# Expert tiles of a four-layer block: one weight offset for both products of a tile, read in groups of six

**Trace summary.** The page is one execution under the profiler, slowest core; times in us unless marked ns, Lnnn a source line. Parts: engine busy times, 40 slices in busy tenths (PEclk is TensorE's granted clock), DMA queues, the critical chain, the costliest instruction groups (busy, mean ns, idle before and its releaser), DMA issues. The chain is left out here.

```text
span 1132.4 us, 14451 instructions
## 1 busy us (share of the span) xinstructions
PE 786.1 (69%) x4731; PEld 580.3 (51%) x4731; DVE 511.3 (45%) x1166; ACT 290.3 (26%) x561; POOL 281.7 (25%) x360
## 2 busy tenths in 40 slices
PE   2187767673633999951268889888988770999990
PEld 1165546453632555530257777776767570565550
DVE  6746667675252223545444445444444215222332
ACT  1031314140001333420104333333334200333330
POOL 3201010101027103435502223232134206401205
PEclk9998888795656999985557666677678655999995
DMA  9500000000103334421644223224120012433433
GB/s 325 179 1 1 0 1 1 0 1 1 51 24 130 113 93 126 124 73 47 89 57 56 30 29 56 31 30 56 30 30 3 1 52 81 147 91 105 144 113 120
DMA packets 63247, 74.73 MB, mean 66 GB/s; under 512 B 9430, under 2 KB 57950, under 8 KB 62570
## 3 DMA queue, kind: packets, MB, share of 16 engines
q1 hardware_dynamic: 57034, 57.03, 20.7%
q0 software_dynamic: 6144, 16.79, 4.7%
HBM read 32.48 MB, written 28.57 MB: 54 GB/s over the span
## 5 line engine op out<-in xcount | busy, mean ns | idle before, releaser
L887 PE MATMUL bank<-f_wgu,f_xt 128*128 x368 | 135.5, 491 | 3.3 <-ACT f_xt L943 3.3
L1046 DVE TENSOR_TENSOR f_hid<-f_act_g,bank 128x176 f32<-128x176 f32 x92 | 31.0, 337 | 191.6 <-ACT f_act_g L950 191.6
L826 POOL DMA_INDIRECT f_back<-ys,f_slots x64 | 62.8, 982 | 194.6 <-DMA ys<-f_yout 157.7
L887 PEld LDWEIGHTS bank<-f_wgu,f_xt 128*128 128x128 f32 x368 | 63.3, 192 | 52.0 <-issue 32.7
L1343 POOL TENSOR_SCALAR_AFFINE_SELECT b_prob<-b_prob 128x512 f32<-128x512 f32 x60 | 38.1, 635 | 202.6 <-ACT b_prob L1633 202.6
L815 POOL DMA_INDIRECT xs<-xn,f_slots x64 | 62.8, 981 | 91.9 <-DVE f_lv L1032 39.6
L1633 ACT ACTIVATE b_prob<-bank 128x1024 f32<-128x1024 f32 x60 | 61.5, 1024 | 69.5 <-PE bank L1465 69.2
L1707 DVE COPY_PREDICATED bank<-b_later,bank 128x512 f32<-128x512 int32 x60 | 41.5, 691 | 75.0 <-PE bank L1436 62.5
L909 PE MATMUL bank<-f_wd,f_hT 48*128 x184 | 64.0, 428 | 0.0
L874 PE MATMUL bank<-ident_sb,f_xin 128*128 128x128 f32 x184 | 36.4, 280 | 36.8 <-DMA f_xin<-xs 36.8
L908 PE MATMUL bank<-f_wd,f_hT 128*128 x184 | 56.4, 388 | 2.6 <-issue 2.6
(11 more groups left out here) (302 smaller groups left out, 1792.1 us busy)
## 6 DMA issues: line engine op xcount, KB each, us to landing
f_xin<-xs SPq DMA_DIRECT2D x92, 128.0 KB, 2.2
ys<-f_yout SPq DMA_DIRECT2D x92, 128.0 KB, 1.7
xs<-f_zero SPq DMA_DIRECT2D x2, 2944.0 KB, 21.1
b_QS<-b_qh SPq DMA_DIRECT2D x32, 128.0 KB, 4.5
b_KS<-b_kh SPq DMA_DIRECT2D x32, 128.0 KB, 4.5
f_wgu<-in_wgu SPq DMA_DIRECT2D x2, 1408.0 KB, 8.5
x_tok<-in_x SPq DMA_DIRECT2D x4, 512.0 KB, 5.6
f_wd<-in_wd SPq DMA_DIRECT2D x2, 1024.0 KB, 5.3
```

Source lines behind the costliest of these rows:

```text
L826: pool.indirect_dma_start(back[:, n % GB, e], None, ys[h], bass.IndirectOffsetOnAxis(slots[:, h, e, i:i + 1], 0)).then_inc(got[n % GB], 16)
L887: mm = pe.matmul(psG[:, g % 2, 0:2 * FH], xt[:, g % 2, k * P:(k + 1) * P], w["gu"][:, k, bass.ds(e, 2 * FH)], start=k == 0, stop=k == KD - 1)
```

**Old kernel.**

| | us |
|---|---|
| median of three runs | 1133.06 |
| lowest, highest | 1128.14, 1144.46 |
| the profiled execution, its own time | 1134.26 |
| its span | 1132.4 |

**Reference program.**

```python
T, D, E, H = 2048, 256, 8, 176
logits = h @ router_w.T                       # (T, E)
probs = softmax(logits)
vals, idx = top_k(probs, 2)
vals = vals / vals.sum(-1, keepdims=True)
combine = zeros((T, E)).at[arange(T)[:, None], idx].add(vals)
for e in range(E):
    gate, up = split(h @ gate_up_proj[e].T, 2)     # 176 columns each
    out += combine[:, e:e+1] * ((silu(gate) * up) @ down_proj[e].T)
```

**Change tried.** The down weights are padded with zeros from 256 to 352 columns for each expert, so that the column of an expert is the same in both weight tensors. One list of offsets is computed instead of two. The offsets of six tiles at a time (five at the end of a half) are read into registers: for the first tile of a stage before its gate/up product, for later groups between the first and the second pair of matmuls of the gate/up product of the tile before the group. The down product takes the register of its tile.

```diff
-    NR = 34
+    NR = 33
+    GROUP = 6
...
-        wd0, wd1 = sb("wd0", [P, NE * D]), sb("wd1", [FH - P, NE * D])
+        wd0, wd1 = sb("wd0", [P, NE * 2 * FH]), sb("wd1", [FH - P, NE * 2 * FH])
...
-        eid_gu, eid_d = sb("eid_gu", [1, 2, NT], I32), sb("eid_d", [1, 2, NT], I32)
+        eid = sb("eid", [1, 2, NT], I32)
...
+                offset = {}
+
+                def load_offsets(j):
+                    h, first = j // NT, j % NT
+                    if first == 0:
+                        pe.wait_ge(route, routed(h, EXPERTS_KNOWN))
+                        pe.wait_ge(w_in, 32)
+                    past_last = min(first + GROUP, NT)
+                    _, values = nc.values_load_multi_w_load_instructions(eid[0:1, h, first:past_last], [mybir.EngineType.PE],
+                                                                         min_val=0, max_val=(NE - 1) * 2 * FH)
+                    for i, value in enumerate(values):
+                        offset[j + i] = value
+
                 def gate_up(j):
                     g = tiles(j)
-                    if j % NT == 0:
-                        pe.wait_ge(route, routed(j // NT, EXPERTS_KNOWN))
-                        pe.wait_ge(w_in, 32)
-                    e = pe.value_load(eid_gu[0:1, j // NT, j % NT:j % NT + 1], min_val=0, max_val=(NE - 1) * 2 * FH)
+                    if j == 0:
+                        load_offsets(0)
+                    e = offset[j]
                     pe.wait_ge(xt_done, g + 1)
                     if g >= 2:
                         pe.wait_ge(hid_done, g - 1)
                     for k in range(KD):
                         mm = pe.matmul(psG[:, g % 2, 0:2 * FH], xt[:, g % 2, k * P:(k + 1) * P], w["gu"][:, k, bass.ds(e, 2 * FH)],
                                        start=k == 0, stop=k == KD - 1)
+                        if k == 0 and j + 1 < G and (j + 1) % NT % GROUP == 0:
+                            load_offsets(j + 1)
                     mm.then_inc(gu_done, 1)
...
                 def down(j):
                     g = tiles(j)
-                    e = pe.value_load(eid_d[0:1, j // NT, j % NT:j % NT + 1], min_val=0, max_val=(NE - 1) * D)
+                    e = offset.pop(j)
...
-                    step(dve.tensor_scalar(eid_gu[:, h], eidf[:], NE - 1.0, 2.0 * FH, ALU.min, ALU.mult))
-                    step(dve.tensor_scalar(eid_d[:, h], eidf[:], NE - 1.0, float(D), ALU.min, ALU.mult))
+                    step(dve.tensor_scalar(eid[:, h], eidf[:], NE - 1.0, 2.0 * FH, ALU.min, ALU.mult))
...
-        "wd": np.asarray(a["L0_ffn_down_proj"]).transpose(2, 0, 1).reshape(FH, NE * D),
+        "wd": np.concatenate([np.asarray(a["L0_ffn_down_proj"]).transpose(2, 0, 1),
+                              np.zeros((FH, NE, 2 * FH - D), np.float32)], 2).reshape(FH, NE * 2 * FH),
```

More of the change, by code:

```diff
@@ L772, in xblk @@
             return x[:, c * D:(c + 1) * D]
-        EXPERTS_KNOWN, SLOTS_KNOWN, DIFF_KNOWN = 20, 28, 31
+        EXPERTS_KNOWN, SLOTS_KNOWN, DIFF_KNOWN = 19, 27, 30
         AT = {NT + 6 + 2 * c: c for c in range(TH)}
```

**Effect.** New time over old: 1.043, so slower.

The changed kernel takes 1179.71 us (median of 10 runs, 1169.53 to 1190.42) against 1132.57 us for the kernel before (10 runs, 1118.73 to 1147.67): a ratio of 1.043, interval 1.038 to 1.049. It is slower, by about 47 us; the profiled spans are 1177.8 and 1132.4 us, 45.4 us apart.

The account below looks back on a forecast made before the run. It took TensorE as the limit inside the expert stages. Load removal -3, group stalls +7, stage starts +2 and a VectorE step -1 gave +5 us, partly discounted: 1136 us, between 1122 and 1152.

Parts of the forecast that it names:

- the one it named: Group loads between the two parts of a gate/up product stall TensorE: 14 times, 7 us taken in all.
- Where TensorE is the limit: Inside the two expert stages TensorE limits; a tile costs 2.88 us, with almost no gap between matmuls.
- The two short pauses of the weight loads: Two 0.33 us pauses per tile belong to the matmuls (48 rows against 128), not issue, and stay; otherwise 18 us return.
- The gain of the load removed: One of two offset loads per tile goes; it shows only as TensorE's 2.6 us idle before the down matmul.
- a VectorE step: One small VectorE step per routing is saved, about half a us together.
- The sum: Terms -3 + 7 + 2 - 1 = +5 us, of which a part is discounted, giving 1136 us.
- The cover: In the gate/up product, the second part is wanted about 1.1 to 1.2 us after the first part's issue.
- How long a group holds the sequencer: Between gate/up parts, one load of six values takes about 1.4 us; 0.5 us stall taken, from 0.2 to 1.6.
- extreme case of six serial loads: A group between gate/up parts takes six separate loads, at least 2.8 us; the time is near 1157 us.
- the prediction's own upper case: Serial loads stall TensorE between gate/up parts up to 1.6 us, 14 times, 23 us; the time is near 1157 us.
- The start of a stage: Each stage's first group stands before its first gate/up product and costs 1 us each.

Follow-up runs that it names:

- all three kernels with groups of six: The changed kernel (1179.71 us), it without bounds checks (1137.53 us), and it with groups loaded behind the second pair of gate/up matmuls (1164.2 us).

**Why the prediction was wrong.**

It forecast 1136 us, between 1122 and 1152, within 2% of before; the kernel takes 1179.71 us, 4.3% more. The main cause is the one it named, but several times as large: TensorE's sequencer is held by each group of register loads and their bounds checks, and TensorE stands still when the matmuls issued ahead have run out. The 14 pauses cost 30.2 us where 7 us were forecast, and slowed matmuls after them another 12.7 us. With groups of one instead of six, and all else of the change kept, the kernel took 1126.1 us against 1135.93 us for the kernel before beside it (ratio 0.995).

- **Where TensorE is the limit: right.** A tile takes 2.88 us in the undisturbed stretches before and after.
- **The two short pauses of the weight loads belong to the matmuls, not to the offset load: right that the offset load is not their cause.** They are still 0.33 us where no register load stands before the gate/up product, and the tile is no faster. That the change between 128 and 48 rows makes them was argued and not tested.
- **The gain of the load removed, forecast as 3 us, and 1 us for a VectorE step: not contradicted.** The 2.6 us of idle time before the down product fell to 0.0. With single loads the kernel was 0.5% faster than before (interval 0.1% to 1.0%, 1 to 11 us). The sum took 4 us for what its text gives as 2.6 us and about half a us.
- **The cover, the time for which matmuls already issued keep TensorE busy, 1.1 to 1.2 us: right.** With a load started at 1026.8 us the first pair ended at about 1028.0, and the second started 0.17 us after the last check. Over all groups at full clock the pause was the hold less 0.97 to 1.11 us.
- **How long a group holds the sequencer, forecast 1.4 us and taken as 0.5 us of pause: the step that failed.** It charged 0.4 us for the load of six, as for one, and 0.17 us for each check, the sum of the two instructions' own durations. Most loads of six took 1.46 to 1.48 us and those of five 1.23 us, against 0.30 us for one. The checks came 0.30 us apart, with gaps between the instructions that a row of durations does not show. The hold is thus 2.6 to 3.3 us, and the pause 1.45 to 2.21 us. The prediction had this size as its extreme case of six serial loads, 2.8 us; here it is one load that is itself longer, and checks. Without the checks the same groups took 1137.53 us, within 0.3% of the kernel before. With groups of three the hold was 1.6 us, the pause some 0.5 us and the time 1159.98 us.
- **The clock: not in the sum.** After seven of the 14 pauses the granted clock was 0.50 instead of 1.00 for a few us, that is 1.2 instead of 2.4 GHz, which cost 12.7 us in all. Therefore even the prediction's own upper case, 23 us for the pauses and about 1157 us in all, fell short. The Trainium skill (TensorE: Matmul & The Clock Gate, Part 1) says that the throttled state is the default and that activity releases it. By that rule, the trace agrees as far as that the clock went back to 0.50 after idle time inside a stage that had run at 1.00; after the other seven pauses it stayed at 1.00.
- **The start of a stage, forecast at 1 us more each: half of it.** The first gate/up product came 3.4 and 3.2 us after the first transposes instead of 1.24 us, 4.1 us for the two. In the first stage the next two tiles ran at half clock as well (4.12 and 4.77 us where 2.44 and 2.87 us had been), another 3.6 us.

The Trainium skill (Runtime: NRT & Kernel Launch, section Instruction fetch mechanics) gives about 200 ns per register for register loads from HBM, also in bulk. By that figure a load of six registers is an estimate of 1.2 us. These loads come from SBUF and are somewhat longer: one value took 302 ns, and two, three, five and six took mostly 0.53, 0.77, 1.23 and 1.47 us, which is some 233 ns for each further register. The shortest load of six, 826 ns, is at 105 ns.

In sum the tiles account for 39.0 us and the stage starts for 4.1 us, of the 45.4 us between the profiled spans.

**What to carry to other kernels.**

A register load costs nothing as long as the instructions issued ahead of it keep the engine busy for as long as the load and its checks take; spread over the tiles, 92 single loads left no wait on issue, while the same values in groups of six stopped TensorE for 1.5 to 2.2 us each time. Before bunching sequencer work, compare the length of the bunch, from the start of its first to the end of its last instruction and not as a sum of durations, with the cover at that place. An engine that runs at full clock can lose a second time when it pauses, as after seven of the 14 pauses here, and a bounds check per value can outweigh the load (1.8 us against 1.47 us for six values).

**What the runs showed of the hardware.**

- A register load of TensorE's sequencer from SBUF took 302 ns for one value (median with single loads; 295 ns at the shortest; the median of the gate/up list before the change was 367 ns), 532 to 547 ns for two, mostly 763 to 786 ns for three (up to 1202 ns), 1229 to 1236 ns for five with checks, and mostly 1463 to 1478 ns for six (820 to 1742 ns over all). The third group of six of the first half took 0.82 to 0.83 us in both stages of all three kernels with groups of six. What makes it short, and the few long ones long, was not found out.
- A bounds check takes the sequencer 0.30 us per value, though its two instructions last 146 and 18 ns.
- In the second stage the clock fell after pauses of 1.45, 1.57, 1.58 and 2.09 us and not after pauses of 2.15, 2.21 and 2.21 us; in the first it fell after 1.63, 2.08 and 2.09 us and not after 1.46, 1.58, 2.09 and 2.20 us. So the length of the pause alone does not decide it; what does was not separated. After pauses of up to 0.68 us (groups of three, and groups of six without checks) it never fell.
